# A three-stage software pipeline over the batches of a two-layer attention kernel

**Trace summary.** How to read it: one execution, slowest core, us unless ns; L and a number is a source line. 1 busy time by engine, 2 the same in 40 slices (tenths; PEclk the granted TensorE clock), 3 DMA queues, 4 the chain that set the end, 5 groups by cost and what they waited for, 6 DMA issues and landing times.

```text
span 1846.5 us, 33792 instructions
## 1 busy us (share of the span) xinstructions
PE 1614.5 (87%) x12078; PEld 1093.9 (59%) x12078; DVE 1204.3 (65%) x2839; ACT 890.2 (48%) x1673; POOL 310.7 (17%) x497
## 2 busy tenths in 40 slices
PE   6899985888989899898989898989898989898987
PEld 5666653565555556565656565656565656565656
DVE  2599976666666666666656575757575666666663
ACT  4588862444444434344435353535444444444443
POOL 4366632010101010101101010101010101010101
PEclk9999997999898989898989898989999899999999
DMA  6344432010101010101010101010101010001010
GB/s 228 138 174 178 175 154 81 24 35 23 34 17 39 11 45 0 57 0 51 6 51 6 45 11 45 11 45 11 45 11 45 11 34 23 34 23 34 23 34 23
DMA packets 37603, 94.14 MB, mean 51 GB/s; under 512 B 4656, under 2 KB 18512, under 8 KB 37200
## 3 DMA queue, kind: packets, MB, share of 16 engines
q1 hardware_dynamic: 34304, 83.98, 12.8%
q0 software_dynamic: 2272, 9.19, 1.3%
q10 hardware_dynamic: 1008, 0.73, 0.1%
HBM read 55.88 MB, written 38.01 MB: 51 GB/s over the span
## 4 chain that ended last, share of the span: by engine, by line
PE 60%; DVE 13%; ACT 7%; issue 4%; DVEq 0%; POOL 0%; ACTq 0%; POOLq 0%
PE bank L1130 12%; PE bank L1110 12%; PE bank L1206 11%; DVE QP L1426 9%; ACT Pt L982 5%; PE bank L1216 4%; PE bank L1186 4%; PE bank L1314 3%; PE bank L1119 3%; PE bank L1153 3%; PE bank L1103 3%; PE bank L1125 2%; PE bank L1195 1%; DVE dead L1364 1%; ACT val L1011 1%
## 5 line engine op out<-in xcount | busy, mean ns | idle before, releaser
L1426 DVE TENSOR_REDUCE QP<-bank 128x4 f32<-128x1024 f32 x256 | 307.3, 1222 | 138.6 <-PE bank L1125 136.6
L982 ACT ACTIVATE Pt<-bank 128x1024 f32<-128x1024 f32 x256 | 262.2, 1024 | 231.0 <-PE bank L1130 231.0
L1130 PE MATMUL bank<-QKT 32*128 32x256 f32 x2048 | 308.9, 421 | 54.3 <-ACT Pt L982 35.5
L1130 PEld LDWEIGHTS bank<-QKT 32*128 32x128 f32 x2048 | 184.0, 193 | 171.7 <-ACT Pt L982 107.9
L1206 PE MATMUL bank<-X3T,w_gu 128*128 128x256 f32 x1088 | 274.2, 386 | 0.6 <-ACT X3T L1001 0.6
L1125 PE MATMUL bank<-QKT 32*128 32x256 f32 x2048 | 256.7, 402 | 0.0
L1206 PEld LDWEIGHTS bank<-X3T,w_gu 128*128 128x128 f32 x1088 | 193.9, 191 | 44.3 <-issue 21.0
L1186 PE MATMUL bank<-Pt,VP 128*32 128x256 f32 x2048 | 156.7, 429 | 12.5 <-DVE O L1439 8.6
L1125 PEld LDWEIGHTS bank<-QKT 32*128 32x128 f32 x2048 | 156.5, 185 | 5.4 <-issue 5.4
L492 PEld LDWEIGHTS bank<-Fh,E 128*128 128x128 f32 x1024 | 119.0, 191 | 54.4 <-issue 53.3
L1216 PE MATMUL bank<-w_down,hid 128*128 128x256 f32 x544 | 142.3, 384 | 1.0 <-DVE hid L1450 1.0
(11 more groups left out here) (264 smaller groups left out, 2807.3 us busy)
## 6 DMA issues: line engine op xcount, KB each, us to landing
o<-stored SPq DMA_DIRECT2D x68, 512.0 KB, 3.2
stored<-o SPq DMA_DIRECT2D x64, 512.0 KB, 2.6
src<-in_fside SPq DMA_DIRECT2D x17, 256.0 KB, 2.7
out_dram<-res SPq DMA_DIRECT2D x17, 256.0 KB, 2.2
X<-in_x SPq DMA_DIRECT2D x16, 256.0 KB, 6.8
qB<-in_cond POOLq DMA_DIRECT2D x1, 2048.0 KB, 7.4
w_gu<-in_gu_wT POOLq DMA_DIRECT2D x1, 2048.0 KB, 16.2
w_down<-in_down_wT POOLq DMA_DIRECT2D x1, 1024.0 KB, 18.0
```

What stands on the lines that cost most here:

```text
L982: nc.scalar.activation(Pt[:, g % 2, 2 * pair:2 * pair + 2].rearrange("p j t c -> p (j t c)"), psum[:, 4 * 512:6 * 512], ACT.Exp).then_inc( ...
L1130: return nc.tensor.matmul(ps[4 + j % 2][:, kt * C:(kt + 1) * C], QKT[j * HP:(j + 1) * HP, g, C + kt * P:C + (kt + 1) * P], QKT[j * HP:(j + ...
L1426: nc.vector.tensor_reduce(QP[:, :, 4 * g + j:4 * g + j + 2, MAX_COL].rearrange("p t h -> p h t"), psum[:, j * 512:(j + 2) * 512].rearrange ...
```

**Old kernel.**

| | before |
|---|---|
| median of 3 runs | 1854.42 us |
| the profiled execution | 1848.3 us, span 1846.5 us |
| granted TensorE clock, mean | 0.955 |
| PE (TensorE matmul) busy | 1614.5 us, 87%, 12078 instructions |
| DVE (VectorE) busy | 1204.3 us, 65%, 2839 instructions |
| ACT (ScalarE) busy | 890.2 us, 48%, 1673 instructions |
| POOL (GpSimd) busy | 310.7 us, 17%, 497 instructions |

**Reference program.**

```python
attn = softmax(einsum('bl,bckl->bck', q, o))          # o: the eight variants, q: cond
x0   = einsum('bck,bckl->bcl', attn, o)                # tok0
x    = rmsnorm(x0, attn_norm_w) * (1 + 0.1*tanh(scale)) + shift
q, k, v = split(x @ qkv_w.T + qkv_b, 3)                # 16 heads of 16
tok1 = x0 + attention(rope(q), rope(k), v, valid) @ out_w.T + out_b
cq   = rmsnorm(tok1, sq_norm_w) @ wq.T + bq
ck, cv = rmsnorm(fside, s_norm_w) @ [wk, wv].T + [bk, bv]
upd  = (attention(cq, ck, cv, valid) @ mha_out_w.T + mha_out_b) * valid_row
tok2 = tok1 + sigmoid([tok1, upd] @ gate_w.T + gate_b) * upd
g, val = split(rmsnorm(tok2, ffn_norm_w) @ gu_w.T + gu_b, 2)   # hidden 1024
out  = tok2 + silu(g) * val @ down_w.T + down_b
```

**Change tried.** The loop's body is now the cross attention of batch r+1, the self attention of batch r+2, and the border between that self attention and its cross attention. The fills move with it. The cross attention of batch b holds the q, k, v projections of b+1, gate and up 5 to 7 and the start of down of b-1. The self attention of n holds the rest of down of n-2, the update and gate of n-1, and the keys and values of n. The border holds gate and up 0 to 4 of n-1. The loop runs 14 times. Ahead of it stand self attention 0, border 0, cross attention 0, self attention 1 and border 1, straight-line, without those fills whose batch does not exist; behind it stand the last cross attention, its tail and its FFN. The FFN of zeros is gone.

The queries and keys of the two attentions get tiles of their own (`QS`, `QX`, `KX`), and `QK`, `QKr` and `QKc` no longer share space with `QKT` and `Pt`. The weights of three norms are multiplied into `w_min` and `w_gu` once, so `X2T` and its copy are gone. `cond` is loaded one row at a time, and the first block's input waits are by groups of batches.

```diff
-                    with pe.Fori(0, B) as b:      # projections, self, border, cross, gate of b; FFN of b-1
+                self_attention(0, tail=False, rest=False)
+                between_attentions(0, tail=False)
+                cross_attention(0, rest=False)
+                self_attention(1, rest=False)
+                between_attentions(1)
+                with pe.Fori(0, B - 2) as r:
+                    cross_attention(r + 1)
+                    self_attention(r + 2)
+                    between_attentions(r + 2)
+                cross_attention(B - 1, ahead=False)
...
+                def cross_attention(b, ahead=True, rest=True):      # TensorE
+                    n, f = b + 1, b - 1
+                    pe.wait_ge(cq_ok, at(b, 2, 2))
+                    turn_heads(b, 1)
+                    pe.wait_ge(X1T_ok, n + 1)
...
+                        if where == "maxima":
...
+                                project(QK_BANKS[0], 0, 0, XT, w_qkv, 0, 2 * L).then_inc(qkv_ps, 1)
+                                pe.wait_ge(QKT_ok, at(b, NG, 6))
+                                project(QK_BANKS[1], 0, 1, XT, w_qkv, 0, 2 * L, (0,))
+                        if (where, g) == ("turned", 0) and ahead:
+                            project(QK_BANKS[1], 0, 1, XT, w_qkv, 0, 2 * L, (1,)).then_inc(qkv_ps, 1)
+                        if (where, g) == ("first pair", 0) and ahead:
+                            pe.wait_ge(qk_ok, at(n, 2, 1))
+                            for tt in range(NT):
+                                v_ = project(FILL, tt * L, tt, XT, w_qkv, 2 * L, L)
+                            v_.then_inc(qkv_ps, 1)
...
+                        if where == "second pair" and g < 3 and rest:
...
+                            gate_up(f, 5 + g, GU_BANKS[5 + g], parts=(0,))
+                        if where == "turned" and g >= 1 and rest:
+                            gate_up(f, 4 + g, GU_BANKS[4 + g], parts=(1,))
+                        if (where, g) == ("second pair", 3) and rest:
+                            down(f, range(0, 3), DOWN_BANK)
+                        if where == "last values" and rest:
+                            down(f, range(3, 5), DOWN_BANK)
...
                     def fill(where, g=None):                        # in self_attention(n), b = n - 1
...
+                                    m = project(FILL, tt * L, tt, OT, w_mout, 0, L)
...
+                            keys_and_values(n, 0, (0,))
+                        if (where, g) == ("turned", 0):
+                            keys_and_values(n, 0, (1,)).then_inc(kv_ps, 1)
...
+                            turn(FILL, upd, updT_ps)
+                        if (where, g) == ("second pair", 0) and tail:
+                            pe.wait_ge(updT_ok, b + 1)
+                            gate(b, 0, (0, 1))
+                        if (where, g) == ("turned", 1) and tail:
+                            gate(b, 0, (2, 3))
...
+                def cross_attention(b, ahead=True, rest=True):      # VectorE
+                    for half in range(2):
+                        maxima(b, 1, 0, half)
+                    if ahead:
+                        qk_add(n, 0)
+                        qk_add(n, 1)
+                        rope(n, 0)
+                    maxima(b, 1, 1, 0)
+                    if ahead:
+                        add_v(n)
+                    maxima(b, 1, 1, 1)
+                    if ahead:
+                        rope(n, 1)
+                    if rest:
+                        gated(f, 5, GU_BANKS[5])
+                    for half in range(2):
+                        maxima(b, 1, 2, half)
+                    divide(b, 1, 0)
...
+                for kt in range(NT):                                # GpSimd, once
+                    f_ = nc.gpsimd.tensor_scalar(w_gu[:, kt, :], w_gu[:, kt, :], n_ffn[:, kt:kt + 1], None, ALU.mult)
+                f_.then_inc(fold_ok, 1)
```

More of the change, by code:

```diff
@@ L206, in build @@
             tables_in = sem1("tables_in")
-            x_in = [sem1(f"x_in{i}") for i in range(B)]
+            x_in = [sem1(f"x_in{i}") for i in range(5)]
             xT_ps, xT_sb, blur_in = sem1("xT_ps"), sem1("xT_sb"), sem1("blur_in")
@@ L873, in _ @@
-                sp.wait_ge(res_ok, B + 2)
-                sp.dma_start(tiles(out[B - 1]), res[:]).then_inc(out_done, 16)
+                load_q(1)
+                load_o(1)
+                load_src(1)
+                load_q(2)
+                load_o(2)
+                load_src(2)
+                load_q(3)
+                load_o(3)
+                with sp.Fori(0, B - 2) as r:
+                    load_src(r + 3)
+                    store(r)
+                    load_q(r + 4)
+                    load_o(r + 4)
@@ L905, in mean_to_rstd, with first_bias @@
                     nc.gpsimd.tensor_tensor(rstd[:, n], mse[:, n], mhalf[:], ALU.pow).then_inc(rs_ok[n], 1)
[L907 to L914, removed]
+                def first_bias(m):
+                    pool.wait_ge(tok0_ok, m + 1)
@@ L925, in _, with key_biases @@
[L925 to L931, removed]
-                    for t in range(NT):
-                        pool.wait_ge(qk_ok, at(b, 2, t + 1))
-                        turned(nc.gpsimd, t, 0).then_inc(rsin_ok, 1)
[L936 to L942, removed]
+                def key_biases(m):
+                    for t in range(NT):
+                        for a in range(2):
+                            c = nc.gpsimd.tensor_copy(
+                                keys(a)[:, t, :, ONE_COL:ONE_COL + 1],
+                                keybias[:, t, bass.ds(m, 1)].unsqueeze(1).broadcast_to([P, H, 1]))
+                    c.then_inc(kb_ok, 1)
@@ L943, in _, with sines, third_rstd @@
+                def sines(m):
+                    for t in range(NT):
+                        pool.wait_ge(qk_ok, at(m, 2, t + 1))
+                        turned(nc.gpsimd, t, 0).then_inc(rsin_ok, 1)
+                def third_rstd(b):
                     for tt in range(NT):
@@ new lines, in border_and_self, with cross @@
+                def border_and_self(n, tail=True):
+                    if tail:
+                        third_rstd(n - 1)
+                    second_rstd(n)
+                    if tail:
+                        last_bias(n - 1)
+                    mean_to_rstd(n + 1, 1)
+                    pool.wait_ge(tok1_ok, at(n, 2, 2))
+                    first_bias(n + 1)
+                def cross(b):
+                    mean_to_rstd(b + 1, 0)
+                    sines(b + 1)
+                    key_biases(b + 1)
@@ new lines, in _ @@
+                mean_to_rstd(0, 1)
+                first_bias(0)
+                mean_to_rstd(0, 0)
+                pool.wait_ge(rope_in, 32)
+                sines(0)
+                key_biases(0)
+                for kt in range(NT):
+                    f_ = nc.gpsimd.tensor_scalar(w_gu[:, kt, :], w_gu[:, kt, :], n_ffn[:, kt:kt + 1], None, ALU.mult)
+                f_.then_inc(fold_ok, 1)
+                border_and_self(0, tail=False)
+                cross(0)
+                border_and_self(1)
@@ L1089, in _, with self_attention @@
-                third_norm(B)
-                third_norm_T(B)
+                def self_attention(n, tail=True):
+                    b = n - 1
+                    heads_T_out(n, 0)
+                    if tail:
+                        attended_T(b, 1, FILL)
+                    maxima_out(n, 0, 0)
+                    softmax_kernels(n + 1)
+                    exponents(n, 0, 0, 0)
+                    if tail:
+                        update_T(b)
+                    exponents(n, 0, 0, 1)
+                    for g in range(1, 4):
+                        maxima_out(n, 0, g)
+                        exponents(n, 0, g, 0)
+                        values_out(n, 0, g - 1)
+                        if tail and g == 2:
+                            gate_tanh(b)
+                        exponents(n, 0, g, 1)
+                    if tail:
+                        third_norm(b)
+                    values_out(n, 0, 3)
+                    source_T(n + 1)
@@ new lines, in between_attentions @@
+                def between_attentions(n, tail=True):
+                    b = n - 1
+                    if tail:
+                        third_T(b)
+                    attended_T(n, 0, 4)
+                    if tail:
+                        gate_and_value(b, 0, GU_BANKS[0])
+                        gate_and_value(b, 1, GU_BANKS[1])
+                    second_T(n)
+                    first_squares(n + 1)
+                    if tail:
+                        for m in range(2, 5):
+                            gate_and_value(b, m, GU_BANKS[m])
+                    first_norm_T(n + 1)
@@ L1227, in attention @@
                         scores_both(b, a, g, 0)
+                        if g == 1:
+                            fill("first values")
                         if g >= 1:
@@ new lines, in keys_and_values, with self_attention, fill @@
```

(219 more changed lines are left out.)

591 lines of the change are left out of this document (277 added, 314 removed).

**Outcome.** The kernel now needs 6.4% less time.

The changed kernel takes 1737.45 us (median of 4 runs, 1734.69 to 1738.23) against 1852.33 us in runs of the kernel before on the same chip. The ratio is 0.9363, with a 95% interval from 0.9305 to 0.942: faster by 115 us. The profiled execution took 1734.69 us, its span is 1732.9 us, and its mean granted clock 0.973 (before: 0.955).

What follows compares the result with a forecast made beforehand. TensorE was taken to bound the kernel's second part. Iterations falling from 95.7 to 87 us (122 us over 14), plus 24.5 us, less 40 to 45 us, saved about 100 us: 1752 us, range 1695 to 1815.

Steps and rivals of the forecast that it cites:

- The waits in the cross attention: TensorE idles about 11 us of a 95.7 us iteration, mostly in the cross attention; filling it removes 3 us of waits.
- The clock: In the cross attention the granted clock falls to 0.79, 0.61 and 0.75; filling recovers 5 to 6 us an iteration.
- The two ends: Outside the loop: dropping a nonexistent batch's FFN saves 24.5 us; unfilled attentions and the thinner end cost 40 to 45.
- Folding the norm weights: Multiplying norm weights into the matrices shortens ScalarE, which is not the bound; no size was given.
- VectorE in order: Cross attention groups each wait 1 us longer for VectorE, clock low: iteration 98 us, kernel 1890 us; over 1% slower, 0.06.

**Why the prediction was right.**

**The main cause is TensorE kept full in the cross attention, by work of neighbouring batches.** The forecast was 1752 us, with 1695 to 1815 us as the range; 1737.45 us was measured, and the mechanism was the one forecast. With gate and up 5 to 7 (three of the FFN's eight blocks, which the prediction called half of that work) and five down products taken out of the cross attention alone, and all else of the change kept, the kernel took 1907.65 us in place of 1737.45, and an iteration 97.4 us in place of 85.8: the whole gain and more. The gain has two parts. The clock is one: eight useless matmuls in the gaps of the old kernel's cross attention brought the clock to 1.00 and the kernel from 1848.74 to 1800.87 us. The gaps themselves are the other: the remaining 5.9 us an iteration, 83 us in the loop, came only with useful work in them.

**The waits in the cross attention.** The prediction read 11 us of idle time an iteration, nearly half of it TensorE waiting for the maxima, and took 3 us of it as recoverable. The place was right and the size too small: idle time went from 11.0 to 4.4 us, 6.6 us less.

**The clock.** It estimated 5 to 6 us an iteration from one cross attention with clocks of 0.79, 0.61 and 0.75 in three stretches of 8 us. That iteration took 96.9 us, 5.1 us more than one at a clock of 1.00, but it was not typical: four of the 15 ran without any dip, at 91.7 us, and the useless matmuls showed 3.4 us in the mean. So the wait term was too small by half and the clock term too large, and that their sum came near is luck: 95.7 to 87 us was forecast, 14 x 8.7 = 122 us; measured were 129.9 us in the loop.

The Trainium skill, page "TensorE: Matmul & The Clock Gate", section "Why this matters for your kernels", names idle gaps of some length between bursts of matmuls as what drops the clock in mid-kernel. The trace agrees only in that idle time went before the fall: here no gap was long. The clock fell in stretches whose longest single wait was 1.4 us, with TensorE busy 69 to 89%.

**The two ends.** The FFN of zeros was to give 24.5 us, and the unfilled attentions and the thinner tail to take 40 to 45 us, a net loss of 16 to 20. Measured: 16 us, 3.8 up to the start of the second batch's cross attention and 12.5 from the start of the last one. That this fits is luck as well. The loss contains the price of folding the norm weights, which the sum did not have: without the folding the same two ends lost 5.3 us (5.3 gained up to the second batch's cross attention, 10.6 lost behind the start of the last). No run measured the FFN of zeros or the unfilled attentions alone; if the 24.5 us are right, the unfilled parts took about 30 us and not 40 to 45.

**Folding the norm weights.** It was called a relief for an engine that is not the bound. That holds in the loop, 0.25 us an iteration. It missed that the multiplication itself stands at the start: 9 us, most of it two VectorE instructions that were held up while GpSimd multiplied the FFN weights (4.09 us in place of 0.71, and 3.84 in place of 0.42). Without the folding the kernel took 1727.9 us.

**VectorE in order.** The case for a slower kernel was that rope, value sums and score products between the maxima would hold TensorE up. The effect exists but is covered: with the FFN work taken out of the cross attention, TensorE waited up to 2.0 us for maxima that stood behind rope and value sums, against 1.4 us at most in the kernel before. With the FFN work in place, the wait for the maxima is 0.7 us an iteration in all, from 5.2, and 0.8 us go to waiting for the value sums (the bias added to the next batch's values).

**Could filling alone have done it?** Not as tried. The old order with FFN work moved into the cross attention reached a clock of 0.99 and no gain, 1854.33 against 1848.21 us. Its idle time rose by 2.0 us an iteration, in the self attention's end and the border, which it had stripped. That points to the third stage as what gives enough independent work for both attentions and the border at once; it was shown for this one redistribution of the old order, not for every one.

**What to carry to other kernels.**

When the bounding engine is nearly 90% busy, look at its idle time by stage. A stage full of 1 us waits lost twice here: the waits, and the clock in them. Adding useless matmuls there is a cheap test that prices the clock apart from the waits; an iteration of the same kernel in which the clock did not fall gives the same price, if there is one. Then count the independent work that is left to fill with. If filling one stage strips another, try another order of the batches, not only other places in the same order. And look where a one-time preparation runs: here it cost 9 us on the path and saved 3.4. Moving it to a stretch where the engines beside it are idle was not tried.

**What the runs showed of the hardware.**

- The granted clock fell in stretches that were 69 to 89% busy, with no wait over 1.4 us, and it fell in some iterations of a loop and not in others. The kernel before had iterations of 91.7 us and of 95 to 98 us with the same instructions. Its runs beside the experiments spread with the clock, from 1830.11 us at a mean granted clock of 0.967 to 1853.39 us at 0.951, with two more at 1864.96 and 1866.47 us and 0.942. With the gaps filled with zeros the four runs lay within 0.6 us.
- While a GpSimd multiplication of 128x2048 float32 ran, two VectorE instructions with two inputs in SBUF were held up: 4.09 us in place of 0.71, 3.84 in place of 0.42. The Trainium skill, page "SBUF — State Buffer", section "Who interferes with whom", says that a VectorE instruction with two SBUF inputs contends with a GpSimd instruction that reads SBUF, and calls the contention an exclusive lock. The trace agrees that the two contend. Blocking for the whole of the other instruction it does not show: each held instruction ends over 1 us before the multiplication beside it (GpSimd's times are rough in the profile), and score products in the same span, also with two SBUF inputs, keep their 0.41 us.
- Matmuls whose moving operand was a tile of zeros brought the granted clock from 0.94 to 1.00 when they stood in the gaps.
